# Whole PV sums and seven shared banks while the turned scores of a sequence run out

## The diff under test

It has three parts. The PV sums of units 0 to 7 are whole (512 columns) in every step, so the seven blocks of unit 7 that were halved are now summed once, at the step of their first half. Outside the steps that have scores, turned tiles and side pieces take all seven banks in one turn; before, the turned tiles had the ring of three and the pieces the four score banks. A turned tile in a score bank waits first until the last maximum of its unit is done.

```diff
-        at = turned_at(step)
-        if at and at[1] % PAIR == 0:
-            for n in range(PAIR):
-                of[("turned", at[1] + n), at[0]] = turn % RING
+        wanted = []
+        if (at := turned_at(step)) and at[1] % PAIR == 0:
+            wanted += [(("turned", at[1] + n), at[0]) for n in range(PAIR)]
+        wanted += [(piece, unit) for piece, unit in AT_STEP[step] if piece[0] in FILLING]
+        for key in wanted:
+            if tile_at(step, 0):
+                of[key] = turn % RING
                 turn += 1
-        for piece, unit in AT_STEP[step]:
-            if piece[0] in FILLING:
-                if tile_at(step, 0):
-                    of[piece, unit] = turn % RING
-                    turn += 1
-                elif turned_at(step):
-                    of[piece, unit] = RING + wide % (BANKS - RING)
-                    wide += 1
-                else:
-                    of[piece, unit] = wide % BANKS
-                    wide += 1
+            else:
+                of[key] = wide % BANKS
+                wide += 1
     return of
...
-            whole = tile_at(step - 2 * half, 0) is not None
+            whole = at[0] < LAST or tile_at(step - 2 * half, 0) is not None
...
                         wait_bank_free(pe, ("turned", u + a), unit)
+                        if bank >= RING:
+
+                            pe.wait_ge(max_done, upto("pair", unit, U // PAIR - 1))
```

## What the kernel has to compute

```python
x = x + _L0_attn_ref(_layernorm(x), ...)     # softmax(q k^T) v, projection
x = x + _L0_ffn_ref(_layernorm(x), ...)      # pos = cumsum(mask): a token's place counts all sequences before it
x = x + _L1_attn_ref(_layernorm(x), ...)     # the same attention shape, scale 1/sqrt(128)
x = x + _L1_ffn_ref(_layernorm(x), ...)      # down(silu(gate(x)) * up(x)) of quantized values
```

## The kernel as it stood

| | |
|---|---|
| median of 3 runs | 530.41 us (529.85 to 530.66) |
| profiled execution, its own time | 530.12 us |
| its span (slowest core, of 525.4 to 528.4) | 528.4 us |
| TensorE busy | 475.4 us (90%) |
| VectorE busy | 451.1 us (85%) |
| ScalarE busy | 354.5 us (67%) |
| GpSimd busy | 194.6 us (37%) |
| 390 to 394 us: TensorE, VectorE, ScalarE busy | 3.94, 1.59, 2.92 of 4 us |
| 402 to 408 us: the same | 5.45, 5.31, 3.85 of 6 us |

### Profiler output for the unedited kernel

One profiled execution on the slowest core, in us unless ns is written; L12 is line 12 of the kernel. 1 busy time (PEld: TensorE's weight loads), 2 busy tenths in 40 slices (PEclk: granted clock), 3 DMA queues, 4 the chain that ended last, 5 costly groups with the idle time before them and its releaser, 6 DMA issues.

```text
span 528.4 us, 9868 instructions; the slowest of 8 cores (525.4 to 528.4 us)
## 1 busy us (share of the span) xinstructions
PE 475.4 (90%) x3178; PEld 154.5 (29%) x3178; DVE 451.1 (85%) x666; ACT 354.5 (67%) x739; POOL 194.6 (37%) x350
## 2 busy tenths in 40 slices
PE   6689999997999999999999999998988966988975
PEld 3122222222332233223232222221234731111434
DVE  5698999996999999899999999999968548884485
ACT  3038888776788888878887887888785121778221
POOL 5827134613553173255317335510225033111123
PEclk9899999998999999999999999999999999799999
DMA  1423311132022103211420321131000005000000
GB/s 40 100 47 114 81 41 25 31 75 52 1 59 61 38 2 88 46 25 34 116 47 3 88 48 23 34 68 35 4 12 1 1 9 113 2 2 3 0 2 20
DMA packets 25698, 21.00 MB, mean 40 GB/s; under 512 B 8296, under 2 KB 23216, under 8 KB 25648
## 3 DMA queue, kind: packets, MB, share of 16 engines
q1 hardware_dynamic: 24688, 19.59, 15.7%
q10 hardware_dynamic: 960, 0.79, 0.7%
HBM read 4.43 MB, written 0.26 MB: 9 GB/s over the span
## 4 chain that ended last, share of the span: by engine, by line
PE 61%; DVE 15%; issue 12%; ACT 5%; POOLq 3%; DMA 2%; POOL 1%; SPq 1%; DVEq 0%; ACTq 0%
PE ps_pv L1184 21%; PE ps_ring L1164 19%; DVE negmax L1383 8%; ACT prob L985 5%; PE ps_s L1168 4%; PE ps_ring L1248 4%; PE ps_ring L1099 2%; PE ps_ring L1295 2%; PE ps_pv L1105 1%; DVE stats L1402 1%; PE ps_ring L1257 1%; PE ps_ring L1237 1%; PE ps_s L1305 1%; SPq L826 1%; PE ps_ring L1206 1%
## 5 line engine op out<-in xcount | busy, mean ns | idle before, releaser
L1383 DVE TENSOR_REDUCE negmax<-ps_s 128x2 f32<-128x1024 f32 x288 | 344.6, 1212 | 29.2 <-PE ps_s L1168 23.7
L985 ACT ACTIVATE prob<-ps_ring 128x512 f32<-128x512 f32 x576 | 309.5, 603 | 66.5 <-PE ps_ring L1164 61.1
L1164 PE MATMUL ps_ring<-qkx 64*128 64x512 bf16 x576 | 190.2, 388 | 16.0 <-ACT prob L985 6.6
L1168 PE MATMUL ps_s<-qkx 64*128 64x512 bf16 x576 | 188.4, 390 | 6.8 <-DMA qkx<-parts 3.5
L1184 PE MATMUL ps_pv<-prob,vx 128*32 128x512 f32 (+1 forms) x1248 | 157.9, 582 | 3.5 <-ACT prob L985 1.2
L1164 PEld LDWEIGHTS ps_ring<-qkx 64*128 64x128 bf16 x576 | 42.4, 93 | 184.1 <-issue 82.3
L658 POOL TENSOR_TENSOR negparts<-negmax,one 128x16 bf16<-128x16 f32 (+1 forms) x40 | 10.1, 252 | 186.4 <-DVE negmax L1383 167.2
L1105 PE MATMUL ps_pv<-zeros,identb 128*128 128x512 bf16 x151 | 41.4, 399 | 12.2 <-POOL identb L855 2.6
L1168 PEld LDWEIGHTS ps_s<-qkx 64*128 64x128 bf16 x576 | 40.6, 93 | 15.1 <-DVE negmax L1383 7.3
L995 ACT ACTIVATE negT<-ps_ring 64x128 bf16<-64x128 bf16 (+1 forms) x38 | 10.3, 270 | 44.5 <-PE ps_ring L1206 44.5
L1184 PEld LDWEIGHTS ps_pv<-prob,vx 128*32 128x32 f32 x1248 | 25.5, 109 | 43.9 <-issue 28.0
(11 more groups left out here) (247 smaller groups left out, 440.7 us busy)
## 6 DMA issues: line engine op xcount, KB each, us to landing
qkx<-parts SPq DMA_DIRECT2D x204, 64.0 KB, 2.0
x_before<-in_x SPq DMA_DIRECT2D x8, 256.0 KB, 2.9
qkx<-negT SPq DMA_DIRECT2D x72, 8.0 KB
w_sb<-in_w SPq DMA_DIRECT2D x2, 512.0 KB
qkx<-zeros SPq DMA_DIRECT2D x28, 32.0 KB, 1.9
qkx<-parts ACTq DMA_DIRECT2D x12, 64.0 KB, 2.3
out<-prob SPq DMA_DIRECT2D x2, 128.0 KB, 1.7
raw<-in_wd SPq DMA_DIRECT2D x1, 176.0 KB, 2.7
```

Of the source, the lines that this page charges most:

```text
L985: sc.activation(prob[:, b % P_RING, hh, :], ps_side[bank], ACT.Exp).then_inc(copied[bank], 1)
L1164: te.matmul(ps_side[bank], kx[slot][rows, h2, P * kt:P * (kt + 1)], qx[slot][rows, h2, :], start=True, stop=True).then_inc(filled[bank], 1)
L1168: last = te.matmul(out, q, k, start=True, stop=True)
L1383: ve.tensor_reduce(negmax[:, unit % 2, u + 1 - PAIR:u + 1], ps_s[pair_place(unit, u)][:], X, ALU.max, negate=True).then_inc(max_done, 1)
```

## A guess before measuring

The last counted sequence's drain, with TensorE nearly always busy, was taken to set the end directly. Terms: +1.0 us there, +0.3 for the expert output's bank, +0.3 in the own sequence, together +1.6 us: 532.0 us, between 529.6 and 533.6.

## Timing with the edit

New time over old: 1.0089, so slower.

The kernel after takes 535.08 us (median), before 530.41 us: a ratio of 1.0089 (95% interval 1.0077 to 1.0102), so it is slower by 4.7 us. The profiled execution has a span of 533.4 us on its slowest core against 528.4 us before, and TensorE is busy for 476.1 us against 475.4 us. Of the 5.0 us that the span grew, 4.3 us are idle time of TensorE.

The account below looks back on a forecast made before the run.

Parts of the forecast that it names:

- The direction, slower: Whole kernel: +1.6 us, to 532.0 us; chances slower 0.56, within 0.2% 0.27, faster 0.17.
- the stretch: Drain of the last counted sequence, about 388 to 408 us, said to set the kernel's end directly.
- 1.3 us more: Last counted sequence's drain: last sum ends some 1.0 us later, plus 0.3 us for an expert output's bank.
- The wait of the first turned pair for the last maximum: Last counted sequence's drain: pair issued at 387.87 must wait for the maximum ending at 388.66; 0.85 us lost.
- In the own sequence the same wait: Own sequence's drain: the wait for the last maximum costs some 0.3 us before the row transfer.
- The wait of a turned tile for an expert output's bank: Last counted sequence's drain: VectorE reads the output late, at 404.68; may add up to 1 us, entered as 0.3.
- The saving: Last counted sequence's drain: 1.0 us from whole sums, 1.1 us from the ring's waits, together 2.1 us of TensorE time.
- waits for exponentials: Last counted sequence's drain: whole sums stand behind their last exponentials; 0.6 and 0.9 us at blocks 11 and 12, 0.5 at 9.
- the terms given for the drain's work and waits: Last counted sequence's drain: 2.1 us saved against waits of 0.85, 0.5, 0.6 and 0.9 us; last sum some 1.0 us later.
- the sum of work and waits, laid in order: Last counted sequence's drain: work and waits laid in order with the stated durations; last sum ends some 1.0 us later.

## Review

### Why the prediction was off in size

The main cause of the measured 4.7 us is that, in the drain of the last counted sequence, turned tiles were put in banks that were not free: the first pair waited 0.88 us for the last maximum of the scores, a later tile 0.80 us for VectorE to read an expert output. With only three of these tiles moved to ring banks that were free, and all else of the change kept, the time fell from 535.08 to 532.08 us, and from 1.0089 to 1.0021 of the kernel before. That is 3.0 of the 4.7 us by the medians and 3.6 by the ratios. 1.83 us of it is the drain made longer at full clock (21.49 against 19.66 us). On the slowest cores of the profiled executions nearly all the rest is TensorE's lower clock: the last sum took 0.87 us more where the clock had fallen.

Point by point:

- The direction, slower, was right, and so was the stretch: from the last maximum to the end of the last counted sequence's sums the kernel went from 19.38 to 21.49 us or more, where 1.3 us more had been forecast.
- The wait of the first turned pair for the last maximum was put at 0.85 us, and measured 0.88 us. But it was counted in full, though TensorE stood idle for 0.50 us behind the same maximum before the change too, ahead of the transposes; what it added was 0.38 us. In the own sequence the same wait was put at 0.3 us; it is 0.45 us there, and the own drain, 12.0 to 12.4 us before, took 12.6 to 13.7 us. Only some 0.5 us of that is the wait; the cores at 13.4 us and more are those on which the clock was low for longer. With that pair also put back in the ring, next to the three tiles of the last counted sequence, six of eight cores were back at 12.1 to 12.3 us.
- The wait of a turned tile for an expert output's bank was described rightly (up to 1 us) but entered the sum with 0.3 us. It measured 0.80 us. This is one term that was sized too small.
- The saving was put at 2.1 us of TensorE time, from whole sums and from the ring's waits. With the three tiles moved, so that the first pair lies ahead of the last maximum's end as before the change, TensorE's work from there to the transpose is 16.92 us, against 18.54 us before: 1.6 us less. It was given back by waits for exponentials, as foreseen: 0.26, 0.49, 0.95 and 1.17 us, where 0.5, 0.6 and 0.9 us had been estimated for the first three. The last sum was left out, though its wait grew too, from 0.51 to 1.17 us. The whole sums alone left the time unchanged (530.82 us, ratio 1.0006, interval 0.9992 to 1.0021).
- Added up, the terms given for the drain's work and waits (0.85, 0.5, 0.6 and 0.9 less 2.1 us) make 0.75 us, and were entered as some 1.0 us. At the full clock the drain grew by 2.1 us, where 1.3 us had been forecast; with what was measured, the first wait's 0.38 us, the bank's 0.80 us, the sums' 0.26, 0.49 and 0.95 us and the last sum's 0.66 us less 1.6 us of work give 1.9 us.
- The step that failed most is that the sum of work and waits, laid in order, used durations at the full clock throughout. Once idle times had been added, the clock fell to 1.2 GHz on four of eight cores at or behind the end of the drain. The last sum then took 1.94 us instead of 1.06, and the stretch from the transpose to the projected output 4.65 to 4.87 us instead of 3.62, 2.1 us in all on the slowest core, and some 0.9 us of longer low clock in the own drain came on top. The sum had no term for either. As the time is that of the slowest core, it is enough that some cores are hit.
- The parts don't add up, in part for the same reason. Each of these counts is of one profiled execution: the new banks alone left the clock full behind the last counted sequence on all cores and cost 0.34%; the whole sums alone had it fall on two cores, and cost nothing measurable; both together had it fall on four (on five when the own drain alone was put back) and cost 0.89%. But of the 2.6 us that neither part alone explains, 0.75 us are there at the full clock too: with whole sums the two bank waits are longer (0.88 and 0.80 us against 0.78 and 0.51), and so are the waits for exponentials. That the clock makes up the rest was not separated.

The Trainium skill, "TensorE: Matmul & The Clock Gate", part 1 on the HAM clock gate, says that this gate has two states, 1.2 and 2.4 GHz, and is set by how busy the engine has been recently. The trace agrees: the granted clock of whole stretches behind idle time is 0.50, that is 1.2 GHz, and the last sum's duration nearly doubles. The same part says that the window in which activity is watched is free-running and isn't reset when a kernel starts; the trace agrees in so far as two cores with the same waits, to 0.01 us in their drains until the last sum, differ in whether the clock fell. That the free run is the reason is the page's word, not shown here.

What stays open: how these 3.0 to 3.6 us split between the two bank waits, since both were taken away at once, and what share of the time belongs to the own sequence's drain. With its new order of banks taken out the ratio went from 1.0089 to 1.0064 in one pair of kernels and from 1.0021 to 1.0020 in another, and in both the intervals overlap. Nor was a version tried in which the halves are kept and the three tiles moved.

### What to carry to other kernels

More buffers in a rotation are only free space where the one that comes up next has been released; where the rotation is taken from another stage, look up for every early user what must have ended first, and give the first ones a buffer that is already free. When idle time is added to TensorE just ahead of work on the critical path, price that work at both levels of the clock, on the slowest of the cores. And a smaller piece of work that looks like overhead (two halves at 0.57 us against one whole at 1.00 us) may be what fills the wait for the producer.

### What the runs showed of the hardware that had not been expected

The intervals of the drain repeat to 0.01 us over cores and executions as long as the clock is full (19.37 to 19.38 us on eight cores before; 19.65 to 19.68 us on all cores of the four kernels with whole sums in which no turned tile waited for a bank). In the kernel after they fall into two groups: 21.49 us where the clock was full up to the last sum, 22.36 us where it was not. The clock turns a deterministic schedule into one with two outcomes per core.

In the own drain the clock falls in the kernel before too (granted 0.50 at 487 to 489 us on core 3). What differs is for how long: in one execution of the kernel with five tiles moved to free ring banks (three of the last counted sequence, two of the own), with the same waits on both cores, core 3 had a granted clock of 0.82, 0.50 and 0.82 in three stretches of 2 us, core 1 had 0.50 in three in a row, and their drains took 12.28 and 13.23 us. Over the eight kernels the longer low clock was on 19 of 24 cores where the drain began with a wait for the last maximum, 0.45 us on each of them, and on 8 of 40 where it didn't: a short wait cost some 0.5 us, and on most cores some 0.9 us more through the clock.
